# The last layer norm of the node stage, moved from feature layout to row layout

**Profiler page.** One profiled execution on the slowest core, in us unless ns is written; L12 is line 12 of the kernel. 1 busy time (PEld: TensorE's weight loads), 2 busy tenths in 40 slices (PEclk: granted clock), 3 DMA queues, 4 the chain that ended last, 5 costly groups with the idle time before them and its releaser, 6 DMA issues.

```text
span 4273.2 us, 49076 instructions
## 1 busy us (share of the span) xinstructions
PE 2937.9 (69%) x7590; PEld 1232.6 (29%) x7590; DVE 2391.5 (56%) x3963; ACT 2258.4 (53%) x3513; POOL 2261.6 (53%) x1885
## 2 busy tenths in 40 slices
PE   2965999744577941468876876576569999996541
PEld 1432222211123421123323222232234444442220
DVE  3975333454587878655569444435754444445761
ACT  0322565410243469678876554553248888885541
POOL 6777777888588700688400578500038870001777
PEclk9975999865798975689987887787779999997775
DMA  5358555544688954555546434756632331226740
GB/s 133 98 167 251 165 166 158 165 130 140 196 234 246 293 167 148 168 156 173 171 154 231 152 99 117 230 166 191 197 120 80 98 103 61 73 77 164 197 118 18
DMA packets 413307, 659.43 MB, mean 154 GB/s; under 512 B 110601, under 2 KB 335610, under 8 KB 413088
## 3 DMA queue, kind: packets, MB, share of 16 engines
q1 hardware_dynamic: 323760, 584.90, 44.6%
q0 software_dynamic: 89456, 73.61, 7.6%
HBM read 397.95 MB, written 290.42 MB: 161 GB/s over the span
## 4 chain that ended last, share of the span: by engine, by line
PE 31%; issue 19%; POOL 17%; DVE 16%; ACT 9%; DMA 4%; DVEq 1%; SPq 1%; POOLq 1%; ACTq 0%
PE banks L1003 25%; POOL gat L901 12%; DVE bufs L1939 5%; DVE bufs L1944 5%; ACT bufs L1355 4%; POOL out L968 4%; PE banks L999 3%; ACT bufs L1357 2%; DVE bufs L1853 1%; PE banks L1016 1%; DMA x1d<-bufs 1%; ACT bufs L1533 1%; DVE bufs L2174 1%; PE banks L993 1%; DVE carry L1941 1%
## 5 line engine op out<-in xcount | busy, mean ns | idle before, releaser
L901 POOL DMA_INDIRECT gat<-tab,gidx x1000 | 1326.2, 1326 | 350.1 <-issue 307.9
L1003 PE MATMUL banks<-bufs,mats 128*128 128x500 f32 (+1 forms) x1850 | 860.3, 690 | 209.2 <-DVE bufs L2282 94.6
L1944 DVE TENSOR_TENSOR bufs<-bufs 128x500 f32<-128x500 f32 x825 | 557.4, 679 | 274.8 <-DMA bufs<-rows 136.7
L1003 PE MATMUL banks<-bufs,C 128*128 128x500 f32 x1000 | 547.2, 678 | 235.9 <-DVE bufs L1944 139.6
L1003 PE MATMUL banks<-bufs,J 128*128 128x500 f32 x1250 | 620.2, 628 | 27.5 <-ACT bufs L1349 27.3
L901 POOL DMA_INDIRECT gat<-in_x,gidx x400 | 520.2, 1301 | 140.7 <-issue 129.8
L892 POOL COPY gidx<-src_info 125x16 int32 (+2 forms) x65 | 20.0, 307 | 982.8 <-DMA tab<-rows_out 979.3
L1355 ACT ACTIVATE bufs<-banks,cols 128x500 f32<-128x500 f32 x625 | 416.9, 667 | 207.1 <-PE banks L1003 207.1
L993 PE MATMUL banks<-ident,bufs 128*125 128x128 f32 x1000 | 230.4, 370 | 389.2 <-DVE carry L1941 194.1
L1003 PEld LDWEIGHTS banks<-bufs,mats 128*128 128x128 f32 (+1 forms) x1850 | 283.3, 212 | 716.6 <-issue 228.0
L1357 ACT ACTIVATE bufs<-bufs 128x500 f32<-128x500 f32 x625 | 387.3, 620 | 19.8
(11 more groups left out here) (215 smaller groups left out, 3366.0 us busy)
## 6 DMA issues: line engine op xcount, KB each, us to landing
x<-bufs SPq DMA_DIRECT2D x200, 250.0 KB
bufs<-x SPq DMA_DIRECT2D x200, 250.0 KB
tab<-rows_out SPq DMA_DIRECT2D x125, 256.0 KB
rows_in<-ov SPq DMA_DIRECT2D x125, 256.0 KB
ov<-gat POOLq DMA_DIRECT2D x60, 512.0 KB
bufs<-rows SPq DMA_DIRECT2D x200, 125.0 KB, 4.8
bufs<-in_xt SPq DMA_DIRECT2D x100, 250.0 KB
out<-rows_out SPq DMA_DIRECT2D x100, 224.0 KB
```

The costliest lines, as they stand in the source:

```text
L901: po.indirect_dma_start(dst[0:TILE, u, at, :], None, source, bass.IndirectOffsetOnAxis(ap=gidx[:, u, t:t + 1], axis=0), bounds_check=bound ...
L1003: return mm(dst, w, v, start=True, stop=True)
L1944: return v.tensor_tensor(out, a, b, op)
```

**Timings so far.**

- median of 3 runs (lowest, highest): 4277.72 us (4272.81, 4279.38)
- profiled execution, its time and its span: 4274.84 us, 4273.2 us
- busy in the span: PE, DVE, ACT, POOL: 2937.9, 2391.5, 2258.4, 2261.6 us
- granted TensorE clock, mean: 0.831
- groups of four chunks in the node stage: 25

**Reference program.**

```python
def _layernorm(x, axis=-1, eps=1e-05):
    m = jnp.mean(x, axis=axis, keepdims=True)
    v = jnp.var(x, axis=axis, keepdims=True)
    return (x - m) / jnp.sqrt(v + eps)
...
    x = _layernorm(x + _L2_gnn_ref(x, edge_index, L2_gnn_W, L2_gnn_b, L2_gnn_gamma, L2_gnn_beta), axis=-1)
    x = _layernorm(x + _L3_gnn_ref(x, edge_index, edge_weight1, L3_gnn_W1, L3_gnn_b1, L3_gnn_W2, L3_gnn_b2), axis=-1)
    return x
```

**Modification.** The last norm is done on rows. For each quarter of a chunk, one product with the data as weights and C as the moving matrix gives centred rows in PSUM; ScalarE squares them into `rows_out`, VectorE sums the 64 squares of each node (8 sums per partition and chunk), ScalarE does Ln and Exp on these 8 numbers, and VectorE multiplies the centred rows in PSUM by them into `rows_out`. The product with C on the whole chunk, the product with J, the transposes and ScalarE's copy of this norm are gone. The roles of the two banks are swapped, and the first product of the next group now waits for the sigmoid of this one.

```diff
--- before.py
+++ after.py
@@ -260,6 +260,7 @@
 
         rows_out = sb("rows_out", [ROWP, 4, TILES, D])
         carry = sb("carry", [128, 1])
+        row_var = sb("row_var", [TILE, 4, TILES])
         mask_rows = sb("mask_rows", [NAT, 2, 250], U8)
         same_in = sb("same_in", [128, BLOCKS, 1 + COLS + 1], U8)
         turned = sb("turned", [128, 4, COLS], U8)
@@ -308,7 +309,7 @@
         P_e6 = Phase(sems, BLOCKS, {"act": 1, "vec": 1, **LN}, {"ld": 2, "st": 1})
         P_e6s = Phase(sems, BLOCKS, {"tr": 1, "sum": 1, "h": 1, "act": 1, "vec": 1, **LN}, {"ld": 2, "st": 1})
         NODE2 = {"h": 1, "act": 1, "vec": 1, **LN, "hid": 1, "relu0": 1, "g": 1, "sig": 1,
-                 "add": 1, "y2": 1, "sq2": 1, "var2": 1, "lnv2": 1, "rstd2": 1, "out2": 1, "row": 1, "evrow": 1}
+                 "add": 1, "row": 1, "sq2": 1, "var2": 1, "lnv2": 1, "rstd2": 1, "evrow": 1}
         P_e7 = Phase(sems, BLOCKS, {"hid": 1, "evs": 1, "evd": 1, "msg": 1, "scan": 4, "vec": 3, "relu1": 1, "h": 1,
                                     "out": 1, "row": 1, "evrow": 1}, {"ld": 2, "lf": 2, "st": 3})
         P_node2 = Phase(sems, NODE_CHUNKS, NODE2, {"ld": 1, "st": 2})
@@ -972,6 +973,12 @@
             in_groups(po, FOURS, body)
 
 
+        def by_tile(rows):
+            return rows.rearrange("p (h j) f -> p j h f", h=2)
+
+        def of_bank(rows):
+            return rows[0:TILE, :].rearrange("p (j h f) -> p j h f", j=4, h=2)
+
         def at_bank(P, u, k):
             return bank[8 // P.slots * u + k][:, 0:COLS]
 
@@ -1287,31 +1294,27 @@
 
                 def body(i, us, more):
                     for u in us:
-
+                        P.wait(pe, "vec", P.at(i, u))
+                        one(at_bank(P, u, 0), C[:, :], P.B["b"][:, u, :]).then_inc(P.s("y"), 1)
+                    for u in us:
                         P.free(pe, "evrow", i, u)
-                        P.wait(pe, "vec", P.at(i, u))
-                        one(at_bank(P, u, 1), C[:, :], P.B["b"][:, u, :]).then_inc(P.s("y"), 1)
-                    for u in us:
-                        variance(P, i, u, 0, buf="d")
+                        variance(P, i, u, 1, buf="d")
                     for u in us:
                         P.wait(pe, "out", P.at(i, u))
-                        one(at_bank(P, u, 0), M["w31"], P.B["o0"][:, u, :]).then_inc(P.s("hid"), 1)
+                        one(at_bank(P, u, 1), M["w31"], P.B["o0"][:, u, :]).then_inc(P.s("hid"), 1)
                     for u in us:
                         P.wait(pe, "relu0", P.at(i, u))
-                        one(at_bank(P, u, 1), M["w32"], P.B["a"][:, u, :]).then_inc(P.s("g"), 1)
+                        one(at_bank(P, u, 0), M["w32"], P.B["a"][:, u, :]).then_inc(P.s("g"), 1)
                     if more:
                         for u in us:
+                            P.wait(pe, "sig", P.at(i, u))
                             h(i + 1, u)
                     for u in us:
-                        if more:
-
-                            P.wait(pe, "act", P.at(i + 1, u))
                         P.wait(pe, "add", P.at(i, u))
-                        one(at_bank(P, u, 0), C[:, :], P.B["o0"][:, u, :]).then_inc(P.s("y2"), 1)
-                    for u in us:
-                        variance(P, i, u, 1, "sq2", "var2", "lnv2", "g")
-                    for u in us:
-                        rows_of(P, i, u, 0, "o1", "out2")
+                        for j in range(4):
+                            last = one(bank[2 * u + 1][0:TILE, 128 * j:128 * j + 128],
+                                       P.B["o0"][:, u, TILE * j:TILE * j + TILE], C[:, :])
+                        last.then_inc(P.s("row"), 1)
                 in_groups_ahead(pe, P, h, body)
                 P.all_done(pe)
             node2(P_node2)
@@ -1625,22 +1628,26 @@
 
                 def body(i, us, more):
                     for u in us:
-                        square(P, i, u, 1, 0.0, "d")
-                    for u in us:
-                        rstd(P, i, u, 0, "h")
-                    for u in us:
-                        sigmoid(P, i, u, P.B["e"][:, u, :], at_bank(P, u, 1),
+                        square(P, i, u, 0, 0.0, "d")
+                    for u in us:
+                        rstd(P, i, u, 1, "h")
+                    for u in us:
+                        sigmoid(P, i, u, P.B["e"][:, u, :], at_bank(P, u, 0),
                                 lambda i, u: P.wait(ac, "g", P.at(i, u)), "add", bias=K["b32"])
                     ac.preload_act_table_set("natural_log_exp_and_others")
                     if more:
                         for u in us:
                             relu(i + 1, u)
                     for u in us:
-                        square(P, i, u, 0, 0.0, "g", "y2", "sq2", "var2")
-                    for u in us:
-                        rstd(P, i, u, 1, "c", "var2", "lnv2", "rstd2", "out2")
-                    for u in us:
-                        rows_evac(P, i, u, 0)
+                        P.stored(ac, "st", i, u)
+                        P.wait(ac, "row", P.at(i, u))
+                        act(by_tile(rows_out[0:TILE, u, :, :]), of_bank(bank[2 * u + 1]), ACT.Square).then_inc(P.s("sq2"), 1)
+                    for u in us:
+                        P.wait(ac, "var2", P.at(i, u))
+                        act(row_var[:, u, :], row_var[:, u, :], ACT.Ln, scale=1.0 / D, bias=K["eps"][0:TILE, :]).then_inc(P.s("lnv2"), 1)
+                    for u in us:
+                        P.wait(ac, "lnv2", P.at(i, u))
+                        act(row_var[:, u, :], row_var[:, u, :], ACT.Exp, scale=-0.5).then_inc(P.s("rstd2"), 1)
                 in_groups_ahead(ac, P, relu, body)
                 P.all_done(ac)
             node2(P_node2)
@@ -2300,21 +2307,27 @@
                 def body(i, us, more):
                     for u in us:
                         P.wait(dv, "rstd", P.at(i, u))
-                        tt(P.B["o0"][:, u, :], at_bank(P, u, 1), P.B["h"][:, u, :], ALU.mult).then_inc(P.s("out"), 1)
+                        P.free(dv, "row", i, u)
+                        tt(P.B["o0"][:, u, :], at_bank(P, u, 0), P.B["h"][:, u, :], ALU.mult).then_inc(P.s("out"), 1)
                     for u in us:
                         P.wait(dv, "hid", P.at(i, u))
                         P.free(dv, "g", i, u)
-                        v.tensor_scalar(P.B["a"][:, u, :], at_bank(P, u, 0), K["b31"], 0.0, ALU.add, ALU.max).then_inc(P.s("relu0"), 1)
-                    for u in us:
-                        P.free(dv, "y2", i, u)
+                        v.tensor_scalar(P.B["a"][:, u, :], at_bank(P, u, 1), K["b31"], 0.0, ALU.add, ALU.max).then_inc(P.s("relu0"), 1)
+                    for u in us:
                         P.wait(dv, "sig", P.at(i, u))
                         tt(P.B["o0"][:, u, :], P.B["e"][:, u, :], P.B["o0"][:, u, :], ALU.add).then_inc(P.s("add"), 1)
                     if more:
                         for u in us:
                             vec(i + 1, u)
                     for u in us:
+                        P.wait(dv, "sq2", P.at(i, u))
+                        v.reduce_sum(row_var[:, u, :], rows_out[0:TILE, u, :, :], mybir.AxisListType.X).then_inc(P.s("var2"), 1)
+                    for u in us:
                         P.wait(dv, "rstd2", P.at(i, u))
-                        tt(P.B["o1"][:, u, :], at_bank(P, u, 0), P.B["c"][:, u, :], ALU.mult).then_inc(P.s("out2"), 1)
+                        root = row_var[:, u, :].rearrange("p (h j) -> p j h", h=2)
+                        v.tensor_tensor(by_tile(rows_out[0:TILE, u, :, :]), of_bank(bank[2 * u + 1]),
+                                        root.rearrange("p j (h o) -> p j h o", o=1).to_broadcast([TILE, 4, 2, D]),
+                                        ALU.mult).then_inc(P.s("evrow"), 1)
                 in_groups_ahead(dv, P, vec, body)
                 P.all_done(dv)
             node2(P_node2)
```

**Estimate beforehand.** TensorE was taken to bound the node stage: 17.95 us kept, 5.2 for the joined products and 0.4 for late squares give 23.5 us per group, 5.3 less, 133 us over 25 groups; forecast 4145 us, range 4108 to 4190.

**After the run.** Faster: a run takes 4.4% less time than it did.

The changed kernel takes 4089.33 us (median of 4, 4074.64 to 4096.3) against 4278.46 us (median of 4, 4272.81 to 4279.38) for the kernel before: a ratio of 0.9556, 95% interval 0.9529 to 0.9584. It is 189 us faster. The profiled execution has a span of 4088.2 us, where the kernel before had 4273.2.

A forecast was written before the change was run, and what follows sets the result against it.

The forecast's parts named there:

- TensorE's work sets the node stage: Node stage: TensorE, busy 93.14 of 100 us, sets the pace; a group falls from 28.82 to 23.5 us.
- The products that centre and transpose cost 1.3 us per chunk: Last norm on TensorE: eight loads and eight moves of 128 columns per chunk take 1.3 us, 5.2 us per group.
- ScalarE's late squares cost 0.4 us per group: Node stage: ScalarE, at some 20 us per group, doesn't take over, but its late squares may cost TensorE 0.4 us.
- The tail (squares, sums, roots and multiplication) runs beside the next group: End of the last norm: sums, roots and multiplication can run beside the next group's centring; standing alone, 2.5 us per group.
- Later stages keep their length: Stages after the node stage: they wait for it and keep their length, so the 133 us gained is all on the path.

**Why the prediction was wrong in size.**

The direction and the main mechanism were right; two terms of the sum were too large: 4145 us with a range of 4108 to 4190 was forecast, 133 us of gain, and 4089.33 us was measured, 189 us of gain.

**TensorE's work sets the node stage: right.** This is the main cause of the outcome: the change took 7.39 us out of TensorE's order in each of the 25 groups, 185 of the 189 us. With one product per chunk put back on TensorE, whose result nobody reads, the kernel took 4173.33 us, 84 us more, 3.37 us for each of the 25 groups; four such products run for 3.35 us. A group of four chunks fell from 28.82 to 21.43 us, and its part ahead of the last norm stayed at 17.95 and 17.94.

**Where the 7.39 us of a group come from.** The variance products (with J) that are gone: 3.37 us, by that run. Joining centring with transposition: 1.87 us; with the two taken apart again in the changed kernel, a group took 23.30 us and the kernel 4134.54. The rest, 7.39 - 3.37 - 1.87 = 2.15 us, is the waiting of the transposes for Ln, Exp and the multiplication of each chunk: they took 4.17 us in the kernel before and take 2.01 us back to back. With Exp left out of the last norm of the kernel before, its group fell by 1.78 us and the kernel to 4222.3 us, so most of that share was measured, too. Beyond the 25 times 7.39 us, the stage gained some 8 us because five groups of the kernel before had lasted 1.5 us longer at a mean granted clock of 0.94, which the forecast left out, and lost some 4 us at its start and end.

**The products that centre and transpose cost 1.3 us per chunk: this step failed.** They take 0.87 us. The prediction counted eight loads and eight moves, got about 1.0 us by doubling the 0.51 us of four loads of a set of transposes, saw 1.9 us as possible if loads don't hide, and took a value between. But the 0.51 us holds the whole last load, which lasts 0.19 us (a mean of 187 ns over 64 such loads): the four start (0.51 - 0.19) / 3 = 0.107 us apart, so eight take 0.86 us. That was in the trace of the kernel before. And the loads do hide: in the changed kernel they run beside the products, and 32 pairs take 3.49 us, 0.109 each. The loads set that pace. With 64 instead of 128 columns moved, the pairs took 3.44 us and the kernel 4088.12 us; with 64 columns loaded as well, 2.01 us. The Trainium skill (page TensorE: Matmul & The Clock Gate, section LDWEIGHTS) puts a weight load's time down to its columns, at columns / 1.2 ns; by that, as an estimate, 125 columns would take 104 ns and 64 columns 53 ns. From start to start the runs show 108 and 63 ns, some 4 and 10 ns above the estimates; a load's own record lasts 189 and 138 ns, so there the measurement differs from the rule and decides. The step from 125 to 64 columns, 51 ns by the estimate, is 45 ns in the starts and 51 ns in the records. The mis-sized term is 4 x 1.3 - 3.49 = 1.7 us per group, 43 us.

**ScalarE's late squares cost 0.4 us per group: this also failed.** They cost nothing. ScalarE starts the next group's squares 0.03 us behind the last small root; the first takes 0.59 us, and TensorE's products with J, which need it, begin 1.08 us after that start, without idle time, when the centring products before them are through. ScalarE was also less loaded than forecast, 18.3 us per group and not some 20: beside its wide roots it lost the copies of the rows, 2.4 us. 25 times 0.4 is 10 us. With the 43 us above, the forecast would have been 133 + 53 = 186 us of gain. That this comes so near to the 189 measured is in part luck: the 8 us of the five long groups, which the forecast left out, are largely set off by the 4 us at the stage's ends and by 5.5 us in later stages, which it left out too.

**The tail (squares, sums, roots and multiplication) runs beside the next group: right, but at no cost only because the roots are small.** With Ln and Exp on 125 x 512 elements instead of 125 x 8, the kernel took 4157.11 us: TensorE then idled 2.32 us per group for ScalarE. The four Ln and four Exp of a group take 2.54 and 2.17 us there, ahead of the squares. A forecast by ScalarE's busy time, 22.2 to 23.5 us per group, missed this run as well; ScalarE was busy for 21.4 of 24.08 us, and what counted was the place of the roots in its order, ahead of squares that TensorE waits for. The Trainium skill (page TensorE: Matmul & The Clock Gate, section Architectural detail: the array is 16× 32×32, not 1× 128×128) calls ScalarE's queue a strict FIFO; the trace agrees: the squares start only behind the last wide root, and TensorE's 2.32 us are the wait for them.

**Later stages keep their length: nearly.** From GpSimd's first copy of the edge stage to the end are 379.9 us before and 385.4 after. No run shows why these 5.5 us were added.

**What to carry to other kernels.**

Where one engine is busy for 93% of a stage, look at its remaining gaps and at what stands in its order, and remove both: here 5.24 us of work and 2.15 us of waiting in each of 25 groups made up 185 of the 189 us. Price a short instruction start to start: an entry of a few records runs to the end of the last one (0.67 us against 0.50 for a set of transposes; 0.51 us for four loads that start 0.107 us apart), and doubling it counts that end twice. When work is moved onto an engine that isn't the limit, check what its order puts behind that work, not only its busy share.

**What the runs showed of the hardware.**

For 32-bit products with weights of 128 rows by 125 columns and at most 128 moving columns the load decides: 0.109 us per pair with 128 columns moved, 0.108 with 64, 0.063 once the load has 64 columns. In the kernel before, gaps of 0.54 us between short transposes were followed, in one group, by a granted clock of 0.51 for 3.5 us; four other groups have the same length and the same mean clock of 0.94, some 1.5 us longer each than their neighbours at 1.00, which have the same gaps. In the changed kernel, where TensorE is busy 98 of 100 us, the mean granted clock from 3200 to 3660 us is 1.00.
